# Masked softmax scores kept in their PSUM bank, in a fused two-layer graph-attention kernel

**Profiler page.** One profiled execution on the slowest core, in us unless ns is written; L12 is line 12 of the kernel. 1 busy time (PEld: TensorE's weight loads), 2 busy tenths in 40 slices (PEclk: granted clock), 3 DMA queues, 4 the chain that ended last, 5 costly groups with the idle time before them and its releaser, 6 DMA issues.

```text
span 1231.1 us, 16776 instructions
## 1 busy us (share of the span) xinstructions
PE 1187.3 (96%) x6161; PEld 1082.7 (88%) x6161; DVE 933.6 (76%) x1872; ACT 489.9 (40%) x985; POOL 593.0 (48%) x573
## 2 busy tenths in 40 slices
PE   8999999999999999999999999999999999999996
PEld 6998799988999889998899988999889998899886
DVE  6778877688776877759777596876978768776687
ACT  4345424354333533444333443334333443235431
POOL 4674363544544545434455345553454444644246
PEclk9999999999999999999999998999999999999998
DMA  7421312113121121211212022220312203110010
GB/s 246 141 63 52 111 52 78 36 35 111 52 78 35 48 98 52 77 35 63 84 52 78 35 86 61 63 66 35 101 46 77 70 18 111 35 52 1 1 52 26
DMA packets 43473, 80.44 MB, mean 65 GB/s; under 512 B 6912, under 2 KB 24832, under 8 KB 43392
## 3 DMA queue, kind: packets, MB, share of 16 engines
q1 hardware_dynamic: 43104, 78.98, 19.5%
q10 hardware_dynamic: 288, 0.39, 0.1%
HBM read 66.72 MB, written 12.64 MB: 64 GB/s over the span
## 4 chain that ended last, share of the span: by engine, by line
PE 77%; POOL 8%; DVE 6%; issue 4%; ACT 4%; DMA 0%; POOLq 0%; DVEq 0%
PE u_ps L394 16%; PE u_ps L396 16%; PE u_ps L395 15%; PE rot_ps L396 9%; PE rot_ps L395 9%; PE rot_ps L394 9%; POOL hw_lo L1108 6%; POOL dg L1120 2%; DVE u_ps L806 2%; PE u_ps L484 2%; ACT et_hi L630 2%; ACT hw_hi L625 1%; PE rot_ps L491 1%; DVE proj L839 1%; DVE e_sb L789 1%
## 5 line engine op out<-in xcount | busy, mean ns | idle before, releaser
L394 PE MATMUL rot_ps<-op_hi 128*128 128x384 f32 (+1 forms) x864 | 309.9, 359 | 0.0
L396 PE MATMUL rot_ps<-op_hi,op_lo 128*128 128x384 f32 (+1 forms) x864 | 306.8, 355 | 0.0
L395 PE MATMUL rot_ps<-op_lo,op_hi 128*128 128x384 f32 (+1 forms) x864 | 305.6, 354 | 0.0
L839 DVE TENSOR_TENSOR proj<-rot_ps,bias 128x384 f32<-128x384 f32 (+1 forms) x288 | 170.2, 595 | 83.7 <-PE rot_ps L396 83.7
L1108 POOL TENSOR_TENSOR hw_lo<-proj,hw_hi 128x768 fp32r<-128x768 f32 x96 | 170.8, 1786 | 114.3 <-ACT hw_hi L625 114.3
L590 ACT ACTIVATE u_off<-u_ps 128x128 f32<-128x128 f32 (+1 forms) x128 | 42.2, 331 | 439.2 <-PE u_ps L396 439.2
L1103 POOL TENSOR_TENSOR hw_lo<-proj,hw_hi 128x384 fp32r<-128x384 f32 x64 | 71.7, 1131 | 254.1 <-ACT hw_hi L618 254.1
L395 PEld LDWEIGHTS rot_ps<-op_lo,op_hi 128*128 128x128 f32 x864 | 162.4, 188 | 12.7
L394 PEld LDWEIGHTS rot_ps<-op_hi 128*128 128x128 f32 x864 | 162.4, 188 | 12.4
L396 PEld LDWEIGHTS rot_ps<-op_hi,op_lo 128*128 128x128 f32 x864 | 162.1, 188 | 11.7
L1120 POOL TENSOR_TENSOR dg<-et_hi,tri 128x256 fp32r<-128x256 f32 x128 | 112.7, 880 | 103.3 <-PE u_ps L396 103.2
(11 more groups left out here) (92 smaller groups left out, 2092.5 us busy)
## 6 DMA issues: line engine op xcount, KB each, us to landing
x<-x_dram SPq DMA_DIRECT2D x16, 768.0 KB, 4.6
out_dram<-z SPq DMA_DIRECT2D x64, 192.0 KB, 1.9
x_norm<-x_dram SPq DMA_DIRECT2D x15, 768.0 KB, 4.3
xt_sb<-x_t_dram SPq DMA_DIRECT2D x15, 768.0 KB, 4.5
adj_a<-adj_t_dram SPq DMA_DIRECT2D x8, 1024.0 KB, 5.2
adj_b<-adj_t_dram SPq DMA_DIRECT2D x8, 1024.0 KB, 5.1
x_norm<-rows_dram SPq DMA_DIRECT2D x15, 512.0 KB, 3.8
x<-w_t_dram SPq DMA_DIRECT2D x4, 576.0 KB, 6.3
```

What stands on the lines that cost most here:

```text
L394: pe.matmul(dst, a_hi, b_hi, start=first and m == 0, stop=False)
L395: pe.matmul(dst[:, 0:b_lo.shape[1]], a_hi, b_lo, start=False, stop=False)
L396: done = pe.matmul(dst, a_lo, b_hi, start=False, stop=last and m == n - 1)
L839: dve.tensor_tensor(blocks(proj[:, t, 0:W_COLS], which), blocks(bank(it, s, "P", t, k)[:, 0:count * P], slice(0, count)), blocks(bias[:, l ...
```

**Starting point.**

| what | value |
|---|---|
| median of 3 runs | 1233.39 us (1232.05 to 1233.98) |
| profiled execution, its own time | 1232.87 us |
| its span | 1231.1 us |
| PE, DVE, ACT, POOL busy | 1187.3, 933.6, 489.9, 593.0 us |
| mean granted TensorE clock | 0.984 |
| granted clock from 608.0 to 611.5 us | 0.51 |
| `et_lo` subtraction on VectorE, mean of 128 | 984 ns |
| sum of the diagonals (128x512 to 128x4), mean of 32 | 686 ns |
| 128x256 and 128x384 PSUM evacuations on VectorE | 419 and 551 ns |
| reading the accumulated sum on VectorE, mean of 64 | 82 ns |
| two `dg` operations before the attention products, at 606.0 us | 1.83 us |
| one uncontended `dg` operation (at 630.89 us) | 0.74 us |
| uncontended `hw_lo`, 128x768 (at 640.08 us) | 1.55 us |
| waits of PE's transposes (L491) for VectorE | 6.1 us in 16 times, longest 0.4 us |

**Computes.**

```python
h = jnp.maximum(_layernorm(x, axis=-1), 0.0)
# one layer:
u = jnp.einsum('bid,bjd->bij', h, h) / temper
a = jax.nn.softmax(u, axis=-1)
delta = a * adjacency_matrix
attn = delta / (jnp.sum(delta, axis=-1, keepdims=True) + 1e-10)
hl = h @ wl.T + b_l
hs = h @ ws.T + b_s
hr = h @ wr.T + b_r
diag_a = jnp.diagonal(attn, axis1=1, axis2=2)
ctx = jnp.einsum('bij,bjd->bid', attn * upper, hl) + diag_a[..., None] * hs + jnp.einsum('bij,bjd->bid', attn * lower, hr)
mean = ctx.mean(-1, keepdims=True)
var = ctx.var(-1, keepdims=True)
o = (ctx - mean) / jnp.sqrt(var + LN_EPS) * g + beta
return (jax.nn.relu(o), None)
# after both layers:
x = x + o
```

**Patch.** The masked scores are written back into their PSUM bank. ScalarE rounds them and VectorE subtracts the rounded part, both reading the bank. Right after each tile's subtraction, one VectorE instruction multiplies that tile's diagonal block by the identity and accumulates the sum. The products that overwrite a bank wait for that tile's diagonal.

```diff
                 def attend(i):
+                    pe.wait_ge(diag_done, at(it, s, i + 1, FOUR))
                     dst = u_ps[i][:, 0:EXT]
...
                 def round_e(i):
                     act.wait_ge(masked, at(it, s, i + 1, FOUR))
-                    act.activation(et_hi[:, i, :], e_sb[:, i, :], ACT.Copy).then_inc(et_hi_done, 1)
+                    act.activation(et_hi[:, i, :], u_ps[i][:, :], ACT.Copy).then_inc(et_hi_done, 1)
...
                     dve.wait_ge(exp_done, at(it, s, t + 1, FOUR))
-                    dve.tensor_tensor(e_sb[:, t, :], u_ps[t][:, :], adj_sb[g][:, t, :],
+                    dve.tensor_tensor(u_ps[t][:, :], u_ps[t][:, :], adj_sb[g][:, t, :],
                                       ALU.mult).then_inc(masked, 1)
...
                 def e_low(i):
                     dve.wait_ge(et_hi_done, at(it, s, i + 1, FOUR))
-                    dve.tensor_tensor(et_lo[:, i, :], e_sb[:, i, :], et_hi[:, i, :].bitcast(F32),
+                    dve.tensor_tensor(et_lo[:, i, :], u_ps[i][:, :], et_hi[:, i, :].bitcast(F32),
                                       ALU.subtract).then_inc(et_lo_done, 1)
+                    dve.scalar_tensor_tensor(out=diag_junk[:, i, :], in0=u_ps[i][:, i * P:(i + 1) * P], scalar=1.0,
+                                             in1=ident[:, :], op0=ALU.mult, op1=ALU.mult,
+                                             accum_out=e_diag[:, i:i + 1]).then_inc(diag_done, 1)
...
-                def diagonals():
-
-                    dve.wait_ge(masked, at(it, s, TILES, FOUR))
-                    dve.tensor_tensor(diag_junk[:, :, :], diagonal_blocks, ident[:, :].unsqueeze(1).to_broadcast([P, TILES, P]),
-                                      ALU.mult).then_inc(diag_cut, 1)
-                    dve.wait_ge(diag_cut, at(it, s, 1, ONE))
-                    dve.tensor_reduce(e_diag[:, :], diag_junk[:, :, :], mybir.AxisListType.X, ALU.add).then_inc(diag_done, 1)
-
...
                     if i == 0:
-                        dve.wait_ge(diag_done, at(it, s, 1, ONE))
+                        dve.wait_ge(diag_done, at(it, s, TILES, FOUR))
```

More of the change, by code:

```diff
@@ L42, in build_digcn @@
     OPS = layers * W_COLS + 2 * n_rows
-    MERGED = (True, True, True, True)
+    MERGED = (True,True,True,True)
     UNIT_BLOCKS = {(t, k): slice(KB * k, KB * (k + 1)) for t in range(TILES) for k in range(3)}
@@ L159, in build_digcn @@
         rows_dram = nc.dram_tensor("rows_dram", [2, 2 * n_rows], F32, kind="Internal").ap()
-        flat_e = e_sb[:, :, :].rearrange("p t n -> p (t n)")
-        diagonal_blocks = flat_e.rearrange("p (b c) -> p b c", c=P)[:, 0:TILES * TILES:TILES + 1, :]
         mean_b = x_norm[:, :, :].rearrange("p t n -> p (t n)")[:, 0:n_rows]
@@ L191, in build_digcn @@
         masked = sem("masked")
-        diag_cut = sem("diag_cut")
         diag_done = sem("diag_done")
@@ L940, in step @@
                         x_variance(next_b)
-                    diagonals()
                     evacuate(0, 2)
```

**Outcome.** The kernel now needs 3.7% less time.

With the change the kernel takes 1187.62 us (median of 4, 1187.51 to 1187.82) against 1233.33 us before (median of 4, 1232.05 to 1233.98). The ratio is 0.963 with a 95% interval of 0.961 to 0.965: 45.7 us less. The forecast was 1213 us, between 1199 and 1231.

The account below looks back on a forecast made before the run. TensorE, busy 96% of the span, was taken as the bound, so VectorE counts only where TensorE waits. Savings of 14 us, 3 us and a quarter of 13 us sum to 20 us: 1213 us, between 1199 and 1231.

Parts of the forecast that it names:

- the mechanism: Layer-1 steps: VectorE's low-part subtractions of E and GpSimd's hw_lo hold each other up when both read SBUF twice.
- Step 3 up to the first `dg` product: Worst step of each pair: earlier evacuation, shorter hw_lo and dg pair save 1.8 us, eight times: 14 us.
- Step 2 and the transposes: The second, 0.5 us dg wait per pair and the transposes' 0.4 us waits may give 3 us more.
- The clock: After the long wait, clock 0.51 for some 3 us; its end would give 13 us, counted at a quarter.
- The slower side: Diagonals ahead of evacuations in all 32 steps delay each 0.37 us or more; TensorE waits, 1246 us; slower 0.09.
- nothing given back by GpSimd: Condition of the 1246 us case: GpSimd's operations offset none of the diagonals' delay, about 0.4 us a step.

**Why the prediction was wrong by more than half of the gain, though it named the mechanism.**

**The main cause.** The subtraction that makes `et_lo` read two operands from SBUF while GpSimd worked on SBUF operands, and the two engines held each other up. With that one operand taken from the PSUM bank (the exponentials there without the mask, in the same size), and mask, rounding and diagonals left as they were, the kernel took 1184.63 us against 1233.34, which is the whole gain of the change (1187.62 us) and 3.0 us more. Its longest subtraction was 682 ns, where the kernel before has 2340. The prediction named this mechanism, and the runs bear it out.

The trace before shows the form of it. In step 2 of one pair VectorE's second subtraction comes up while tile 2's `hw_lo` is running:

```profile
560.73 2.19 POOL L1108 TENSOR_TENSOR hw_lo<-proj,hw_hi 128x768 fp32r<-128x768 f32 x1 [1.90 <-ACT hw_hi L625]
...
561.12 2.34 DVE L794 TENSOR_TENSOR et_lo<-e_sb,et_hi 128x512 fp32r<-128x512 f32 x1
```

The `hw_lo` ends at 562.91 us and the subtraction at 563.46 us, 0.55 us later, where a free subtraction takes 0.67 us. In all 16 steps of layer 1 the stretched subtraction ends 0.55 us after the `hw_lo` beside it. That is one operation waiting for the other to finish, not two at half speed. The Trainium skill says in "SBUF — State Buffer", section "SBUF: two separate sides", that a VectorE operation with two SBUF inputs and a GpSimd operation that reads SBUF contend for a port pair, an exclusive lock that the first to start holds for the whole instruction. The trace agrees in these 0.55 us.

The prediction read 0.67 to 0.71 us for the subtractions elsewhere. These are the smallest and the middle value; in layer 0 another 16 take 1.22 to 1.23 us. It cost the forecast nothing, as TensorE's time in the steps of layer 0 hardly moved (783.2 to 782.8 us for all stretches but step 2 and the attention products of step 3).

**Step 3 up to the first `dg` product, said to give 1.8 us a pair, 14 us: mis-sized, measured 17.5 us.** The prediction set two subtractions and two diagonals at about 2.0 us in place of 2.94, so that the evacuation behind them would come 0.9 us earlier. From the first subtraction to the start of that evacuation they take 1.61 us in place of 2.87: 1.26 us earlier. Adding up the durations was the slip. The records of neighbours overlap: a subtraction of 0.68 us is followed by the next start 0.60 us later, a diagonal of 0.28 us by the next 0.20 us later. Tile 3's `hw_lo` (1.55 us in place of 2.05) and the two `dg` operations (1.41 us from the first start to the last end, in place of 1.86) came about as the prediction had them. The three gains make 2.2 us a pair, where 4.94 us from the first attention product to the first `dg` product became 2.75.

**Step 2 and the transposes, said to give 3 us more: mis-sized, measured 13.0 us.** TensorE's listed waits in step 2 were 4.1 us for `dg` and 6.1 us of the transposes for VectorE's evacuations; the prediction took 3 us of these 10.2 and gave no reason why the rest should stay. But step 2 has the same stretched subtraction as step 3, 2.34 us at 561.12 us, and it delays the same evacuations. With the change the whole wait for `dg` went, and that of the transposes fell to 2.5 us. Each wait also cost more than the idle time listed for it: the twelve transposes of one pair went from 2.70 to 2.01 us, 0.69 us less, while their listed waits went from 0.76 to 0.32 us, 0.44 us less. TensorE's stretches in step 2 became shorter by 6.6 us up to the attention products, by 5.5 us up to the first `dg` product and by 0.9 us behind it.

**The clock, 13 us "if the shorter wait no longer brings this", counted at a quarter: this step failed.** The quarter was a weight that no number stood behind, and all of it came. The attention products behind the first `dg` product of step 3 took 74.1 us in the eight steps in place of 88.6, with a granted clock of 1.00 where it had been 0.51 for some 3 us. It came because the waits of 1.78 and 0.96 us became 0.24 and 0.52 us. That the idle time is the cause was shown with the waits of the kernel before filled by products that nothing reads: the waits for GpSimd ended as late as before, the clock stayed at 1.00, and the kernel took 1218.36 us, 15.0 us less. The Trainium skill says in "TensorE: Matmul & The Clock Gate", section "What's actually happening", that the clock is throttled by default and that activity releases it. The trace agrees: 0.51 behind the idle waits and 1.00 behind the filled ones.

**The slower side, 1246 us by diagonals ahead of the evacuations: the cost is real and small, and its path was another.** The diagonals alone, put into the kernel before, made it 7.3 us slower (1240.64 us). With the operand of the subtraction still in SBUF, they pushed each last subtraction of layer 1 behind the start of tile 3's `hw_lo`, so that it was held up too (1.91 us in place of 0.67), and the transposes then waited 20.7 us in place of 6.1. With the subtractions short, the rest of the change, of which the diagonals are the part that adds work ahead of the evacuations, costs 3.0 us: 1187.62 against 1184.63 us. TensorE's timeline has 4.3 us more in step 2 up to the attention products, and a little less elsewhere. What saved the change is that "nothing given back by GpSimd" did not hold: tile 3's `hw_lo` became 0.50 us shorter and the two `dg` operations 0.45 us.

In sum, 14 + 3 + 3 us were forecast for step 3, step 2 and the clock, and 17.5 + 13.0 + 14.5 us came, with 0.4 us in the rest. Of the 25 us that the forecast lacked, the clock is 11.5, step 2 is 10.0 and step 3 is 3.5.

**What to carry to other kernels.**

Where VectorE and GpSimd both read SBUF with two operands side by side, look at the longest instruction of the form and not at its mean, and at when it ends. Here it ended 0.55 us after GpSimd's, every time in layer 1, and taking one operand from PSUM removed the collision (2.34 us at the longest, then 0.68). Then price what TensorE's wait sets off: the products behind it at half clock were worth 14.5 us here, nearly as much as the 17.5 us saved ahead of them. And take the pieces of such a change apart: moving the one operand alone took 3.0 us less than the whole change, which also moves the mask, the rounding and the diagonals. That kernel subtracts from scores without the mask, so it shows what the operand is worth and cannot stand in for the change; a kernel with the right values and as little work was not run.

**What the runs showed of the hardware that was not expected.**

The granted clock fell although no single wait of TensorE in that stretch was longer than 1.78 us, with three attention products between it and the next of 0.96 us. With 14 extra products in the waits it did not fall there, nor with the operand moved alone, where one wait of 1.03 us was left. It fell for some 3 us at a time in step 3 of every pair, and for some 7 us in two of the eight, which is why the rest of the attention products took 10.5 to 10.8 us there in six pairs and 12.0 to 12.1 us in two. Idle time was needed for the fall, as the filled waits show, but the waits alone do not settle it: with the diagonals alone put into the kernel before, waits of 1.71 and 0.48 us left the clock at 1.00 in one pair, and in another 1.72 and 0.49 us were followed by the fall. Why was not tried.

In the collisions read here the engine that comes up second is the one that waits. VectorE waited when the subtraction came up during `hw_lo` (2.34 us in place of 0.67); GpSimd waited when its `dg` came up during the cut of the diagonals (1.25 us in place of 0.72). A shift of 0.2 us turned it round: the last subtraction, 0.03 us ahead of tile 3's `hw_lo`, took 0.67 us and the `hw_lo` 2.05 us; with the diagonals alone it came 0.18 us behind and took 1.91 us, and the `hw_lo` 1.55 us.

One stretch stays open: tile 2's `hw_lo` takes 1.86 us and tile 3's 1.55 us with no VectorE instruction of two SBUF operands beside either, with the change and with the operand of the subtraction moved alone. What adds the 0.3 us was not tried.
